# The rank of a selected key: exclusive or and a tree of minima in place of absolute differences and a reduction

**Trace summary.** One profiled execution on the slowest core, in us unless ns is written; L12 is line 12 of the kernel. 1 busy time (PEld: TensorE's weight loads), 2 busy tenths in 40 slices (PEclk: granted clock), 3 DMA queues, 4 the chain that ended last, 5 costly groups with the idle time before them and its releaser, 6 DMA issues.

```text
span 674.8 us, 14951 instructions
## 1 busy us (share of the span) xinstructions
PE 614.0 (91%) x4497; PEld 500.6 (74%) x4497; DVE 550.4 (82%) x1873; ACT 386.7 (57%) x1007; POOL 379.3 (56%) x454
## 2 busy tenths in 40 slices
PE   2867999999999999999889769999999999999897
PEld 1766888888888888888765537777777677777676
DVE  4765788888878778877754998999999999999991
ACT  2475777787777777777641515535634633643740
POOL 6465556755665566656510564664674584574650
PEclk9979999999999999999897779999999999999999
DMA  8940000000000000000000001000000002000000
GB/s 261 340 165 1 1 0 3 1 0 0 0 0 0 0 0 0 1 2 0 1 1 2 0 32 32 9 23 31 31 0 31 31 0 78 8 8 9 1 8 17
DMA packets 19269, 19.04 MB, mean 28 GB/s; under 512 B 2194, under 2 KB 17698, under 8 KB 18980
## 3 DMA queue, kind: packets, MB, share of 16 engines
q1 hardware_dynamic: 19236, 18.64, 8.2%
HBM read 12.87 MB, written 1.57 MB: 21 GB/s over the span
## 4 chain that ended last, share of the span: by engine, by line
PE 35%; DVE 30%; POOL 15%; issue 13%; ACT 3%; POOLq 1%; DVEq 1%; DMA 1%; SPq 0%; ACTq 0%
POOL rn L347 8%; PE psum L1107 6%; PE psum L1206 5%; PE psum L1035 4%; POOL pbias L362 4%; DVE wh L659 4%; DVE ss L540 3%; PE psum L1220 3%; PE psum L1120 3%; DVE S L555 3%; DVE tix L745 3%; DVE pTs L563 2%; DVE dif L770 2%; PE psum L1057 2%; PE psum L1045 2%
## 5 line engine op out<-in xcount | busy, mean ns | idle before, releaser
L816 ACT ACTIVATE S<-S,rowmin 96x98 f32<-96x98 f32 (+1 forms) x256 | 103.5, 406 | 64.2 <-DVE rowmin L555 64.2
L412 POOL TENSOR_TENSOR pxy<-epx 128x1024 f32<-128x1024 f32 x48 | 90.3, 1902 | 84.5 <-ACT epx L965 84.5
L555 DVE CUSTOM_DVE_ANT_0 S<-psum,pbias 96x98 f32<-96x98 f32 (+1 forms) x256 | 63.6, 302 | 54.6 <-PE psum L1057 35.6
L362 POOL TENSOR_TENSOR pbias<-dist,slope 96x292 f32<-96x292 f32 x64 | 62.3, 974 | 35.1 <-POOL rn L347 14.4
L347 POOL TENSOR_TENSOR rn<-rn,half 128x12 f32<-128x12 f32 x32 | 75.7, 2367 | 2.7
L573 DVE TENSOR_SCALAR S<-S,rrec 96x98 f32<-96x98 f32 (+1 forms) x256 | 64.6, 312 | 2.2
L659 DVE SCALAR_TENSOR_TENSOR wh<-psum,gsil 128x1024 f32<-128x1024 f32 x48 | 58.5, 1220 | 6.4 <-PE psum L1220 4.1
L1045 PE MATMUL psum<-Wkv_sb,aTv 128*96 (+1 forms) x512 | 62.5, 276 | 0.0
L1035 PE MATMUL psum<-Wq_sb,xnT 128*128 128x128 f32 (+1 forms) x384 | 60.9, 282 | 0.0
L1035 PE MATMUL psum<-Wkv_sb,aT 128*128 128x128 f32 (+1 forms) x384 | 59.6, 279 | 0.0
L1045 PEld LDWEIGHTS psum<-Wkv_sb,aTv 128*96 128x96 f32 x512 | 59.0, 166 | 0.0
(11 more groups left out here) (144 smaller groups left out, 1433.7 us busy)
## 6 DMA issues: line engine op xcount, KB each, us to landing
oTs<-oT SPq DMA_DIRECT2D x8, 512.0 KB, 3.5
Wkv_sb<-Wkv SPq DMA_DIRECT2D x1, 2048.0 KB, 9.5
oT<-patches SPq DMA_DIRECT2D x4, 384.0 KB, 6.4
out<-hid SPq DMA_DIRECT2D x12, 128.0 KB, 1.7
Wq_sb<-Wq SPq DMA_DIRECT2D x1, 1024.0 KB, 5.0
Wout_sb<-Wout SPq DMA_DIRECT2D x1, 1024.0 KB, 11.6
Wup_sb<-WupT SPq DMA_DIRECT2D x1, 1024.0 KB, 13.5
down_sb<-downT SPq DMA_DIRECT2D x1, 1024.0 KB, 12.3
```

The costliest lines, as they stand in the source:

```text
L362: nc.gpsimd.tensor_tensor(pbias[:, hh, :], dist[:], slope[:, bass.ds(m * 2 + hh, 1)].broadcast_to([QB, SC]), ALU.mult).then_inc(a_bias, 1)
L412: nc.gpsimd.tensor_tensor(pxy[:, h], e[:, h * EX:(h + 1) * EX].unsqueeze(2).broadcast_to([P, EX, NKEY]), e[:, RH * EX + h * NKEY:RH * EX + ...
L555: nc.vector.tensor_tensor_reduce(out=S[:, b, hh, lo:lo + cnt], in0=bank[3 + hh][0:QB, lo:lo + cnt], in1=pbias[:, hh, lo:lo + cnt], scale=1 ...
L816: nc.scalar.activation(S[:, b, hh, lo:lo + cnt], S[:, b, hh, lo:lo + cnt], ACT.Exp, bias=rowmin[:, b, hh, q:q + 1], scale=-1.0, accum_out= ...
```

**Old kernel.**

- median of 3 runs: 681.64 us (678.09 to 681.91)
- profiled execution, its own time: 676.59 us
- its span in the profile: 674.8 us
- TensorE busy in matmuls: 614.0 us (91%)
- VectorE busy: 550.4 us (82%)
- ScalarE busy: 386.7 us (57%)
- GpSimd busy: 379.3 us (56%)
- mean granted TensorE clock: 0.97

**Reference program.**

```python
q = jnp.einsum('btd,ed->bte', hidden_states, W_q)
q = q.reshape(b, t, 2, h, n).transpose(2, 0, 1, 3, 4)
sim = jnp.einsum('pbthn,hkpn->pbthk', q, keys)        # h = 4 heads, k = 64 keys
scores_xy, idx_xy = jax.lax.top_k(sim, 8)
sx, sy = (scores_xy[0], scores_xy[1])
ix, iy = (idx_xy[0], idx_xy[1])
all_scores = (sx[..., :, None] + sy[..., None, :]).reshape(b, t, h, 64)
all_idx = (ix[..., :, None] * nk + iy[..., None, :]).reshape(b, t, h, 64)
scores, pk = jax.lax.top_k(all_scores, 8)
indices = jnp.take_along_axis(all_idx, pk, axis=-1)
de = down_embed[indices]
ue = up_embed[indices]
w = jax.nn.silu(jnp.einsum('btd,bthkd->bthk', hidden_states, de) * jax.nn.softmax(scores, axis=-1))
experts_states = jnp.einsum('bthk,bthkd->btd', w, ue)
```

**Patch.** The iota, the scaled index and their combination become 2-byte integers. Where a key is the chosen one, the exclusive or of `32*key + rank + 1` and `32*key` is the rank plus 1, else it is 32 or more. Three minima over halves of the eight ranks, each waiting for the one before it, stand right behind it and replace the reduction near the step's end.

```diff
-SEL_LEN = 29
+SEL_LEN = 31
...
-        ioy = sb("ioy", [P, NKEY, TOPK], fp16)
+        ioy = sb("ioy", [P, NKEY, TOPK], i16)
...
-        tiy = tmp("tiy", [P, RH, TOPK], fp16)
+        tiy = tmp("tiy", [P, RH, TOPK], i16)
...
-        dif = tmp("dif", [P, RH, NKEY, TOPK], fp16)
+        dif = tmp("dif", [P, RH, NKEY, TOPK], i16)
...
                     kd = sel(nc.vector.tensor_tensor(
                         dif[:], ioy[:].unsqueeze(1).broadcast_to([P, RH, NKEY, TOPK]),
-                        tiy[:].unsqueeze(2).broadcast_to([P, RH, NKEY, TOPK]), ALU.subtract))
+                        tiy[:].unsqueeze(2).broadcast_to([P, RH, NKEY, TOPK]), ALU.bitwise_xor))
+                    for w in (TOPK // 2, TOPK // 4):
+                        after(kd)
+                        kd = sel(nc.vector.tensor_tensor(dif[:, :, :, 0:w], dif[:, :, :, 0:w], dif[:, :, :, w:2 * w],
+                                                         ALU.min))
+                    after(kd)
+                    nc.vector.tensor_tensor(nr[:, :, 0:NKEY].unsqueeze(3), dif[:, :, :, 0:1], dif[:, :, :, 1:2],
+                                            ALU.min).then_inc(f_nr, 1)
                 if a:
                     ffn_norm(t + 2)
...
                 if c:
                     weights(t, 3)
                 if b:
-                    after(kd)
-                    nc.vector.tensor_reduce(nr[:, :, 0:NKEY], dif[:], axis=AX.X, op=ALU.min,
-                                            apply_absolute_value=True).then_inc(f_nr, 1)
                     dve.wait_ge(f_ohx, 3 * t + 5)
                     nc.vector.tensor_reduce(nr[:, :, NKEY:], ohx[:], axis=AX.X, op=ALU.max).then_inc(f_nr, 1)
```

More of the change, by code:

```diff
@@ L37, in build_program @@
                   q_scale, k_scale, null_k, null_v, Wout, WupT, WdownT, Wr, keysT, downT, upE, out):
-    fp32, fp16, u32 = mybir.dt.float32, mybir.dt.float16, mybir.dt.uint32
+    fp32, fp16, u32, i16 = mybir.dt.float32, mybir.dt.float16, mybir.dt.uint32, mybir.dt.int16
     ALU = mybir.AluOpType
```

**Outcome.** The kernel now needs 4.8% more time.

The changed kernel takes 713.34 us (median of 4 runs, 709.61 to 714.17), the kernel before in the same runs 679.87 us. The ratio is 1.0482, with a 95% interval of 1.0425 to 1.0539: slower by about 33 us. The direction is the one forecast; the time lies 12 us above the forecast of 701 us and 0.3 us above the upper end of the range that the prediction gave.

A forecast was written before the change was run, and what follows sets the result against it. The VectorE-TensorE round of waits was taken to bound the feed-forward part. Three minima (0.68, 0.41, 0.28 to 0.42 us) plus waits add 1.8 to 2.0 us in 11 of 12 tiles, about 20 us: 701 us, range 691 to 713.

The forecast's parts named there:

- The path: Feed-forward round of waits between VectorE and TensorE, about 24.4 us per tile; added work lies on it, the removed reduction outside.
- The exclusive or at the price of the subtraction: VectorE's combination at line 770: the exclusive or was taken to cost the subtraction's 1.21 us.
- the two smaller minima: VectorE, ahead of the third-head multiply: 512 elements about 0.41 us, the last 0.28 to 0.42 us, each plus 0.14 us waiting.
- VectorE gains 0.3 to 0.5 us per tile in its own sum: VectorE's total work per feed-forward tile was to shrink by 0.3 to 0.5 us, spent waiting for TensorE.
- The first alternative: If the round has slack and VectorE's sum sets the pace, 12 times 0.3 us come off: about 678 us.
- The second alternative: If the minima run at one element per cycle, the round grows by 2.7 us: about 711 us.

**Why the prediction was right, and where its sizes were off.**

The main cause: the change puts 2.37 us of VectorE's work ahead of the multiply by the third head's mask, on the one path that goes round between VectorE and TensorE, and takes away 2.28 us that stood off that path. With the old fp16 differences and the old single reduction, moved to the new place and nothing else, the kernel takes 712.58 us against 713.34 with the change; with the integers and the exclusive or kept and one reduction at the old place it takes 678.55 us, the time of before (ratio 1.0013, 0.9977 to 1.0048).

- *The path was forecast rightly.* The prediction said that the multiply by the third head's mask (below, the third-head multiply) releases TensorE, that TensorE's work up to the weight transposes releases VectorE's first-head multiply, and that the reduction taken away lay beside this path. The round grew from 24.53 to 26.88 us, by what was put ahead of that multiply; TensorE's part of it stayed at 13.1 us. The norm, which the prediction did not name as a wait, lies in the same delayed stretch.
- *The exclusive or at the price of the subtraction* held: the combination of line 770 took 1,211 ns for 2,048 elements both times.
- *The step that failed in size: the two smaller minima.* The prediction took them from the rate of the combination, 0.41 us for 512 elements and 0.28 to 0.42 us for 256. They took 0.62 and 0.61 us; only the one of 1,024 came as forecast, 0.69 for 0.68 us. Each of their inputs is one pair, or one element, out of every group of eight. With contiguous halves of the same sizes in their place they took 0.425 and 0.292 us, so the pattern is what costs, not the type or the conversion. With them the stretch from the combination to the third-head multiply grew by 2.37 us and not by 1.8 to 2.0; in 11 rounds that is 26 us and not 20.
- *A term that was left out: TensorE's clock.* TensorE, which before had waited at most 0.2 us for VectorE in a middle round, now waits 1.2 us for the norm and 1.1 us for the multiply in each; behind these waits the granted clock fell to 0.50 (1.2 GHz) for 3.4 us in two middle rounds of the profiled execution, which took about 28.4 us instead of 26.9, and in the last full one. That is some 4 us; together with the 26 us, 30 of the 32.6 us by which the feed-forward part grew. The rest lies at the stage's beginning and end, where the clock was low for longer too (10.2 us in place of 6.8 at about 400 us, and 3.4 us more from 681 us); how much of the rest that is was not taken apart. That the waits bring the lower clock is read from their order in the trace; no run tests it by itself.
- *"VectorE gains 0.3 to 0.5 us per tile in its own sum"* was wrong: VectorE's program grew by 2.37 us in that stretch and lost some 2.2 us with the reduction, so nothing was gained. The first alternative, 678 us with VectorE's sum as the limit, fell: the round grew, and VectorE now waits 1.72 us for TensorE in it, 0.27 us before.
- *The second alternative, 711 us with minima at one element per cycle*, comes near the measured time by luck: the largest minimum ran at the combination's full rate, and the round grew by 2.35 us, not by the 2.7 of that alternative.

So the direction and the path were right, and the 701 us were 12 us too low for the measured 713.34, 0.3 us beyond the range's upper end of 713: some 6 us by the two smaller minima, some 4 us by the clock, and a rest that is not taken apart. What the prediction did not ask is whether the tree of minima would do better at the reduction's old place. It would not: there the kernel took 732.28 us, as GpSimd's work beside them stretched each minimum to about 2 us.

**What to carry to other kernels.**

Before an operation is replaced by a cheaper one at another place in an engine's program, look at which wait of the neighbours ends behind the old place and which behind the new one; here moving the old reduction alone cost 34 us (712.58 against 678.37 us), and with the cheaper operations at that place the kernel took as long (713.34 us). An operation with two inputs in SBUF is also priced by what GpSimd does at that moment: beside it the single-input reduction of 2.28 us gave a kernel of 678.55 us and the three minima one of 732.28. Price a small strided operation from a row with the same pattern, not from a rate per element.

**What the runs showed of the hardware.**

**The minima, VectorE operations with two inputs in SBUF, waited for GpSimd's work, and it for them.** At the reduction's old place, beside GpSimd's sums and products, the minima of 1,024, 512 and 256 elements took 1.79, 2.10 and 2.08 us instead of 0.69, 0.62 and 0.61; the first and the third ended 0.5 us after an instruction of GpSimd did, somewhat less than the time that they take alone, and GpSimd's products took 2.10 us on average instead of 1.91. With GpSimd's work there cut to 64 of 1,024 columns the minima took 0.68, 0.65 and 0.62 us, and the kernel 679.43 us in place of 732.28. The reduction, with one input, was 2.28 us beside the same work. The Trainium skill (SBUF — State Buffer, "Who interferes with whom") says that a VectorE instruction with two SBUF inputs contends with a GpSimd instruction that reads SBUF, that the later one waits until the earlier has finished, and that a reduction doesn't contend; by these numbers, the traces agree in all three.

**One or two 2-byte integers out of each 16 bytes cost nearly as much as four.** The minima over groups of eight 2-byte integers took 693, 624 and 607 ns for inputs of four, two and one out of each group (1,024, 512 and 256 elements), and 692, 425 and 292 ns on contiguous halves: below four out of each 16 bytes the time hardly falls with the count. The Trainium skill (SBUF — State Buffer, "Door 1: The DMA port swizzle") says that SBUF has 16-byte lines, that at least two accesses should fall on a line for full bandwidth, and that each access to a new line pays a penalty. The trace agrees if two neighbouring 2-byte integers are one access, which no run here tests: four out of each line then ran at the contiguous rate, and two or one did not.
